# Tables loaded on change, a front part one round further ahead, and time blocks of 32 64 64 64 32 steps

**Profile.** The page is one execution under the profiler, slowest core; times in us unless marked ns, Lnnn a source line. Parts: engine busy times, 40 slices in busy tenths (PEclk is TensorE's granted clock), DMA queues, the critical chain, the costliest instruction groups (busy, mean ns, idle before and its releaser), DMA issues.

```text
span 889.3 us, 6571 instructions
## 1 busy us (share of the span) xinstructions
PE 523.9 (59%) x2064; PEld 344.0 (39%) x2064; DVE 373.8 (42%) x720; ACT 571.4 (64%) x778; POOL 173.7 (20%) x192
## 2 busy tenths in 40 slices
PE   5667475746406455832683656932658697878524
PEld 4556353524304333421452333521435355545201
DVE  1376355402458701157489111257792021611160
ACT  4862788849418774922894747822776879987334
POOL 0422302350111534012016050112031011000201
PEclk9877777767856987775797678975888889998657
DMA  8651110040130004031000040022000000000000
GB/s 266 261 160 41 53 54 1 1 106 0 36 71 1 1 0 106 1 76 31 1 0 1 0 106 1 1 68 50 0 1 1 0 12 1 1 1 0 12 0 13
DMA packets 22034, 34.13 MB, mean 38 GB/s; under 512 B 12008, under 2 KB 16624, under 8 KB 20976
## 3 DMA queue, kind: packets, MB, share of 16 engines
q1 hardware_dynamic: 22000, 33.72, 13.7%
HBM read 30.56 MB, written 3.15 MB: 38 GB/s over the span
## 4 chain that ended last, share of the span: by engine, by line
ACT 30%; PE 27%; DVE 24%; issue 11%; POOL 4%; DMA 2%; SPq 1%; POOLq 0%; DVEq 0%; ACTq 0%
ACT L1029 9%; PE psS L715 5%; PE psF L699 5%; ACT hid L1033 4%; DVE norm L1294 3%; DVE work L1297 3%; DVE R L1315 3%; ACT hS L896 2%; PE psM L748 2%; DVE zb L1265 2%; DVE H L1326 2%; DVE pbuf L1312 2%; DVE D L1319 2%; DVE D L1313 2%; PE psM L755 2%
## 5 line engine op out<-in xcount | busy, mean ns | idle before, releaser
L699 PE MATMUL psF<-h,we1s 128*128 128x512 f32 (+1 forms) x320 | 165.8, 611 | 87.7 <-ACT hid L1033 87.6
L1029 ACT ACT_TABLE_LOAD x160 | 205.3, 1283 | 2.8
L715 PEld LDWEIGHTS psS<-we2s,hid 128*128 128x128 f32 x1024 | 155.3, 221 | 82.7 <-issue 48.3
L715 PE MATMUL psS<-we2s,hid 128*128 128x128 f32 x1024 | 158.9, 306 | 15.8 <-ACT hid L1033 13.3
L1033 ACT ACTIVATE hid<-psF,col 128x512 f32<-128x512 f32 (+1 forms) x160 | 96.3, 602 | 69.7 <-PE psF L699 68.0
L699 PEld LDWEIGHTS psF<-h,we1s 128*128 128x128 f32 x320 | 64.5, 229 | 137.8 <-ACT hid L1033 101.1
L1632 POOL TENSOR_TENSOR QS<-H,work 128x512 f32<-128x512 f32 x32 | 46.9, 1470 | 279.9 <-DVE H L1326 195.7
L973 ACT ACTIVATE A<-ag 128x512 f32<-128x512 f32 x32 | 18.9, 621 | 95.8 <-DVE H L1326 95.8
L1339 DVE SCALAR_TENSOR_TENSOR acc<-psS,gate,acc 128x128 f32<-128x128 f32 x128 | 36.5, 342 | 85.6 <-PE psS L715 85.4
L553 PE MATMUL psB<-sq,C 128*128 128x512 f32 (+3 forms) x36 | 24.9, 784 | 69.2 <-ACT sq L875 69.2
L1326 DVE TENSOR_TENSOR_SCAN H<-A,D 128x576 f32<-128x576 f32 x32 | 44.3, 1385 | 22.9 <-ACT A L973 17.4
(11 more groups left out here) (197 smaller groups left out, 826.8 us busy)
## 6 DMA issues: line engine op xcount, KB each, us to landing
krep<-scratch_dram SPq DMA_DIRECT2D x24, 256.0 KB, 5.7
wrep<-scratch_dram SPq DMA_DIRECT2D x24, 256.0 KB, 5.7
hid<-fold_mats_dram SPq DMA_DIRECT2D x22, 256.0 KB, 6.1
we1s<-we_dram SPq DMA_DIRECT2D x1, 2048.0 KB, 10.8
we2s<-we_dram SPq DMA_DIRECT2D x1, 2048.0 KB, 15.3
krep<-scratch_dram SPq DMA_DIRECT2D x16, 128.0 KB, 2.8
wrep<-scratch_dram SPq DMA_DIRECT2D x16, 128.0 KB, 2.8
scratch_dram<-work SPq DMA_DIRECT2D x6, 256.0 KB, 2.0
```

The lines of the kernel that those rows point to most:

```text
L699: mm(bank[name][:, 0:ncols(w)], we1s[:, e, k * P:(k + 1) * P], h2[w % 2][:, 0:ncols(w)], start=True, stop=True).then_inc(s_hid_mm, 1)
L715: last = mm(bank[name][:, t * P:(t + 1) * P], hid[n % 2][:, k, t * P:(t + 1) * P], we2s[:, e, k, :], start=(k == 0), stop=(k == HT - 1))
L1029: nc.scalar.preload_act_table(ACT.Silu)
```

**Old kernel.**

| | before |
|---|---|
| median of 3 runs | 889.08 us (888.29 to 891.16) |
| profiled execution | 891.07 us, span 889.3 us |
| busy, share of the span | PE 523.9 us (59%), PEld 344.0 (39%), DVE 373.8 (42%), ACT 571.4 (64%), POOL 173.7 (20%) |
| mean granted TensorE clock | 0.781 of full speed |
| chain that ended last, by engine | ACT 30%, PE 27%, DVE 24%, issue 11% |

**Computes.**

```python
# layer 0, mixer: a gated delta rule, 16 heads of width 8
q = _l2norm(_depthwise_conv_silu(jax.nn.silu(x @ Wq.T + bq), conv_q, n_))
k = _l2norm(_depthwise_conv_silu(jax.nn.silu(x @ Wk.T + bk), conv_k, n_))
v = _depthwise_conv_silu(jax.nn.silu(x @ Wv.T + bv), conv_v, n_)
a = jax.nn.sigmoid(x @ Wa.T + ba)
bgate = jax.nn.sigmoid(x @ Wb.T + bb)
...
S_new = at * S - at * bt * outer_Sk_k + bt * outer_v_k
ot = jnp.einsum('bhd,bhde->bhe', qt, S_new)
...
# layer 0, feed-forward: 8 experts of 512 hidden units, top 2 (all are computed, the gate is zero for the rest)
logits = jax.nn.silu(xt @ rw1 + rb1) @ rw2 + rb2
...
h = jax.nn.silu(jnp.einsum('nd,edh->enh', xt, we1) + be1[:, None, :])
eo = jnp.einsum('enh,ehd->end', h, we2) + be2[:, None, :]
y = xt + jnp.einsum('ne,end->nd', w, eo)
...
# layer 1, mixer: projection, causal convolution, state-space mix with normalised decays (chunks of 64)
y = _ssd(xh, A, CHUNK)
...
# layer 1, feed-forward: W_exp, 9 butterfly stages, gelu, 9 butterfly stages, W_con
h = butterfly(h, up_weights, D_HIDDEN)
h = jax.nn.gelu(h + up_bias, approximate=False)
h = butterfly(h, down_weights, D_HIDDEN)
```

**Patch.**

1. ScalarE keeps the name of the table that is loaded and loads one only when the next function needs another.
2. The blocks have 32, 64, 64, 64, 32 steps.
3. The front is started in round r for block r+3 (layernorm to first tap), and its convolution, norms, key products and `solve` are done in round r for block r+2, one round ahead of its chunks. The prologue takes in the first part of block 2 and the `solve` of block 1. `route` and its exponential move to the end of the round before.
4. For this, buffers are doubled or split: `krep` and `wrep` are two halves of 32 steps each, `qn` and `XV` two each, `A9` 2 to 4, `H` 3 to 4; `u` shares `ssdb`, no longer `zb`; `p` is laid out by halves of 32 steps.
5. The loads of the expert weights are issued from ScalarE, no longer from SyncE's queue. The steps are placed in other slots.

```diff
-TWS = [32, 32, 64, 64, 64]
+TWS = [32, 64, 64, 64, 32]
...
-        krep = sb("krep", P, DH, COLS)
-        wrep = sb("wrep", P, DH, COLS)
+        krep = [sb(f"krep{i}", P, DH, HC) for i in range(2)]
+        wrep = [sb(f"wrep{i}", P, DH, HC) for i in range(2)]
...
-        A9 = [sb(f"A9{i}", P, NB * DH, CH + 1) for i in range(2)]
+        NA = 4
+        A9 = [sb(f"A9{i}", P, NB * DH, CH + 1) for i in range(NA)]
...
-        NH_ = 3
+        NH_ = 4
...
+            held = [None]
+
+            def table(kind):
+
+                if held[0] != kind:
+                    held[0] = kind
+                    if kind == LN_EXP:
+                        nc.scalar.preload_act_table_set(LN_EXP)
+                    else:
+                        nc.scalar.preload_act_table(kind)
...
                 c = ncols(w)
-                nc.scalar.preload_act_table(ACT.Silu)
+                table(ACT.Silu)
                 act.wait_ge(s_hid_mm, n + 1)
...
             def spread_solved(w):
...
-                if w > 0:
-                    sp.wait_ge(s_prod_done, chunks(w)[0])
-                else:
-                    sp.wait_ge(s_mod_mm, 1)
-                for d in range(DH):
-                    sp.dma_start(wrep[d::DH, :, 0:n], scratch[w, 1, :, 0:n].rearrange("(h e) n -> h e n", e=DH)).then_inc(s_wrep_in, 16)
+                for i, h in enumerate(halves(w)):
+                    if h > 1:
+                        sp.wait_ge(s_prod_done, CPH * (h - 1))
+                    elif h == 1:
+                        sp.wait_ge(s_mod_mm, 1)
+                    for d in range(DH):
+                        sp.dma_start(wrep[h % 2][d::DH, :, :], scratch[w, 1, :, i * HC:(i + 1) * HC].rearrange(
+                            "(h e) n -> h e n", e=DH)).then_inc(s_wrep_in[h % 2], 16)
...
             convolve(1)
+            carry_hf(2)
+            carry(2)
+            ln(("front", 2))
             for i in range(len(chunks(0))):
                 chunk(0, i)
+            for g in range(4):
+                couple(1, g)
+            ln(("moe", 0))
+            solve(1)
+            route(0)
...
                 if r > 0:
                     mix_expert(r - 1, EXPERTS - 2)
-                if r < W:
-                    route(r)
+                if n < W:
+                    convolve(n)
                 if r > 0:
                     mix_expert(r - 1, EXPERTS - 1)
                     experts_branch(r - 1)
-                if o < W:
-                    solve(o)
...
+                for k in range(4):
+                    for i in range(k * step, (k + 1) * step):
+                        chunk(o, i)
+                    if r < W:
+                        mix_expert(r, k)
...
+                if m_ < W:
+                    carry_hf(m_)
+                    ln(("front", m_))
+                    carry(m_)
...
+                if n < W:
+                    solve(n)
...
+                if o < W:
+                    route(o)
```

More of the change, by code:

```diff
@@ L81, in mixed, with nrows, pairs @@
     return EXPERTS * sum(tiles(i) for i in range(w)) + (e * tiles(w) if e else 0)
+def nrows(w):
+    return NB * len(halves(w))
+def pairs(n):
+    return sum(len(halves(w)) == 2 for w in range(n))
 def finished(w):
@@ L94, in ln_order @@
 def ln_order():
-    order = [("front", 0), ("front", 1), ("moe", 0)]
-    for m in range(W + 1):
-        v = [v for v in finished(m - 1)] if m > 0 else []
+    order = [("front", 0), ("front", 1), ("front", 2), ("moe", 0)]
+    for r in range(W + 1):
+        v = [v for v in finished(r - 1)] if r > 0 else []
         if v:
             order.append(("ssd", v[0]))
-        if m + 2 < W:
-            order.append(("front", m + 2))
+        if r + 3 < W:
+            order.append(("front", r + 3))
+        if r + 1 < W:
+            order.append(("moe", r + 1))
         if v:
             order.append(("ffn", v[0]))
-        if m + 1 < W:
-            order.append(("moe", m + 1))
     return {key: i for i, key in enumerate(order)}
@@ L164, in program @@
         brS = sb("brS", P, COLS)
-        work = sb("work", P, 4, COLS)
-        qn, kn, XV, XK = (work[:, i, :] for i in range(4))
+        qn = [sb(f"qn{i}", P, COLS) for i in range(2)]
+        kn = sb("kn", P, COLS)
+        XX = sb("XX", P, 3, COLS)
+        XV = [XX[:, 0, :], XX[:, 2, :]]
+        XK = XX[:, 1, :]
         cpd = XK
@@ L401, in bt, with rows, hbt, by_half @@
             return ap.rearrange("p (b t) -> p b t", b=NB)
+        def rows(ap):
+            return ap.rearrange("p (r t) -> p r t", t=HALF)
+        def hbt(ap):
+            return ap.rearrange("p (h b t) -> p h b t", b=NB, t=HALF)
+        def by_half(ap):
+            return ap.rearrange("p b (h t) -> p h b t", t=HALF)
         def bci(ap):
@@ L775, in _ @@
                 project(1, i)
-            fold(3)
-            fold(4)
+            center(("front", 2))
+            variance(("front", 2))
+            fold(2)
             square_sums(1)
-            for i in range(5, STAGES):
+            for i in range(3, 6):
                 fold(i)
+            for g in range(4):
+                key_products(1, g)
+            for i in range(6, STAGES):
+                fold(i)
+            for i in range(5):
+                project(2, i)
             attn_out(0)
@@ L784, in _ @@
             router(0)
-            for g in range(4):
-                key_products(1, g)
+            logits(0)
             pe.wait_ge(s_we1_in, 16)
@@ L791, in _ @@
                 v = vs[0] if vs else None
-                n, o = r + 2, r + 1
-                for e in range(EXPERTS):
-                    for q in range(4):
-                        if r < W:
[L796 to L803, removed]
+                o, n, m_ = r + 1, r + 2, r + 3
@@ L804, in _ @@
+                for s in range(4 * EXPERTS):
+                    e, q = s // 4, s % 4
+                    if r < W:
+                        first(r, e, q)
+                    if e > 0 and r < W:
+                        second(r, e - 1, q)
+                    elif e == 0 and 0 < r:
+                        second(r - 1, EXPERTS - 1, q)
+                    if r < W:
+                        if s == 2:
                             gate_rows(r)
-                        if (e, q) == (1, 1) and r < W:
+                        if s == 3:
@@ L831, in _ @@
[L831 to L851, removed]
@@ L852, in _ @@
-                        if o < W:
[L853 to L863, removed]
+                    if s == 5 and r > 0:
+                        experts_back(r - 1)
@@ new lines, in _ @@
+                    if n < W:
+                        if s == 6:
+                            square_sums(n)
+                        if s in (12, 13):
+                            key_products(n, s - 12)
+                        if s in (18, 19):
+                            key_products(n, s - 16)
+                    if v is not None:
+                        if s == 7:
+                            center(("ssd", v))
+                        if s == 8:
+                            variance(("ssd", v))
+                        if s == 10:
+                            ssd_in(v)
+                        if s == 26:
+                            ssd_out(v)
@@ new lines, in _ @@
+                    if m_ < W:
+                        if s == 16:
+                            center(("front", m_))
+                        if s == 17:
+                            variance(("front", m_))
+                        if s == 22:
+                            project(m_, 0)
+                            project(m_, 1)
+                        if s == 23:
+                            project(m_, 2)
+                            project(m_, 3)
+                        if s == 24:
+                            project(m_, 4)
@@ new lines, in _ @@
+                    if o < W:
+                        hs = halves(o)
+                        if s == 15 and len(hs) > 1:
+                            attn_out(hs[0])
+                        if s == 22:
+                            attn_out(hs[-1])
+                        if s == 24:
+                            center(("moe", o))
+                        if s == 25:
+                            variance(("moe", o))
+                        if s == 27:
+                            router(o)
@@ new lines, in _ @@
+                    if v is not None:
+                        if s == 28:
+                            center(("ffn", v))
+                        if s == 29:
+                            variance(("ffn", v))
+                    if s == 30 and o < W:
+                        logits(o)
+                    if v is not None:
+                        if s == 30:
+                            ffn_up(v, 0)
+                            ffn_up(v, 1)
+                        if s == 31:
+                            ffn_up(v, 2)
+                            ffn_up(v, 3)
+                            ffn_down(v)
@@ L880, in ln_scale @@
                 k = ln_tile(key)[2]
```

(161 more changed lines are left out.)

260 lines of the change are left out of this document (86 added, 174 removed).

**Outcome.** New time over old: 0.8198, so faster.

The changed kernel takes 729.69 us (median of 4 runs, 728.28 to 730.59) against 890.05 us (888.29 to 891.16) of the kernel before in the same comparison: ratio 0.8198, 95% interval 0.8178 to 0.8219. It is 160 us faster.

A forecast was written before the change was run, and what follows sets the result against it. No engine is full; one chain hopping between engines in their fixed orders bounds the kernel. 889 - 60 - 96 + 30 + 20 = 783 us, then 30 us off for the blocks: 753, rounded to 750; 8 in 10 between 695 and 805.

The forecast's parts named there:

- both main mechanisms: On the chain between engines: fewer ScalarE table loads, 60 us, and the solve with its way through DRAM leaving it, 96 us.
- deeper buffers: Chunks: doubling `A9` and `H` loosens them a little; no time of its own in the sum.
- a loss of 50: Prologue and rounds: 30 us for the longer prologue and 20 us given back for moved work.
- Table loads: `hidden` on ScalarE: 82 us of loads in the chain, about a quarter left, so about 60 us leave.
- Solve and way through DRAM: Start of four rounds: VectorE's solve and the wait until the first chunk, 24 us a round, leave the chain: 96 us.
- 20 us given back: Rounds: moved convolution, norms and solve must still fit; chunks and TensorE's matmuls show instead, costing 20 us.
- Prologue: Before the rounds: takes over block 2's first part and block 1's solve and norms, 64 steps wide, costing 30 us.
- Blocks: Last round of experts, 98 us for 64 steps, is now for 32; round 1 takes 64: 30 us gained.
- Tail: End of the kernel: its 67 us have no experts ahead to save and stay.
- The way to a slower kernel: In-order engines wait for early-placed steps, prologue grows 100 us or more, rounds stay chained through convolution: about 900 us; slower 0.03.

**Why the prediction was right, and which of its terms were off.**

The forecast was 750 us, between 695 and 805, and faster with a chance of 0.96. Measured: 729.69 us. The direction, the range and both main mechanisms hold; every term of the sum but the tail was mis-sized, and that the forecast came within 20 us is in part luck. One way from the old kernel to the new, run by run: table loads 48 us, new blocks 21, deeper buffers 7, the moved front with all that goes with it 24, the early solve 61, some 160 us in all. The forecast gave 60, 30, next to nothing, a loss of 50 (30 for a longer prologue, 20 for the moved work) and a gain of 96. Of these the loss of 50 us, which came out as a gain of 24, is the largest miss; the solve, forecast 35 us too high, and the loads and blocks, 21 us too high together, offset most of it.

**The main cause.** Two things together make the 160 us. The first is the order: with the front and the solve of a block one round ahead of its chunks, VectorE no longer stands 56 us for the solve's way through DRAM and 85 us for the key products (which the solve needs). With tables, blocks and the deeper chunk buffers already in the old order the kernel took 814.1 us; the whole change takes 729.7, so the new order and what changed with it (split buffers, other slots, the weights' loads on another queue) are worth 84 us on top of them. Of that, 61 us are the solve alone: the changed kernel with only the solve moved back to the start of the round took 790.3 us. The second is the table loads, which stood on ScalarE ahead of each of the 160 activations of `hidden`: loading on change alone took the old kernel from 889.2 to 841.4 us, and loading at each call again took the changed one from 729.7 to 812.3. The two interact, so their shares can't be added freely.

**Table loads, forecast 60 us.** They gave 48 us in the old order. The method was to take the share that `hidden`'s loads have of the chain that ended last, 82 us, and leave a quarter in. The count was about right: ahead of `hidden` 30 of 160 loads stay in the old order and 26 in the new (of all 218, 74 and 71), each where another function has come between. What failed is that the rest of the chain's share would come off whole: with 144 loads gone, `hidden` waited 166 us for its matmul and not 70. In the new order 170 more loads cost 83 us. The Trainium skill, "ScalarE: Activation LUTs", section "What ACT_TABLE_LOAD costs", gives about 1283 ns for a load plus a drain of about 1380 ns for every switch to another set. The trace agrees with the first figure and not with the second: see the last section.

**Solve and way through DRAM, forecast 96 us.** The place was right, the size was not: 61 us, about 15 us in each of four rounds with chunks, not 24. Two things are missing between the two. With the solve late but the spread in halves, solve and wait take 77 us in VectorE's row over the four rounds (10.3 us of solving for a block of 64 steps and 8.2 for the last one, 9.1 to 9.9 us of waiting), where the old kernel took 25 to 26 us for a block of 64 steps; so some 19 of the 96 us go to the halves and to the shorter last block, whenever the solve is done. Of the 77 us, 16 cost nothing: the likely reason is that TensorE and ScalarE go on with the experts meanwhile, which was not tried apart. The sum took the whole hole in VectorE's row for the loss. (The 24 us that it read there leave out the first microsecond of the solve, which begins at 228.8 us.)

**20 us given back for the moved front: wrong in sign.** I took the moved convolution, norms and key products as work that must now fit in the rounds. But moving them took a wait away too, and with the longer prologue included it was a gain of 24 us. From the old order with tables, blocks and buffers (814.1 us) to the new order with a late solve (790.3 us) 24 us were won. Between the traces of the late solve and of the old order with tables and blocks (spans 786.9 and 818.0 us) the prologue grew by 46 us and the tail by 7, and the rounds fell by 84 us, the 7 us of the buffers included. Which of its parts did so, the front's lead, the new slots, the earlier routing, the halves of `krep` and `wrep`, or the weights' loads on another queue, was not tried apart; VectorE's wait for the key products in the rounds, 68 us in the old order with tables and blocks, is gone in the changed kernel and in the one with the late solve too, which points to the lead.

**Prologue, forecast 30 us more.** It is 48 us more, of which 15 go with the blocks: with the old blocks in the new order it ended at 136.5 us. In the timeline of after:

```profile
97.81 1.36 DVE L1374 TENSOR_TENSOR_SCAN H<-A,D 128x576 f32<-128x576 f32 x1
...
120.06 0.62 POOL L1626 TENSOR_SCALAR ag<-ag 128x512 f32<-128x512 f32 x1 [30.51 <-ACT bg L976]
...
121.22 4.60 POOL L1686 TENSOR_TENSOR QS<-H,qn 128x512 f32<-128x512 f32 x4
```

The last scan of block 0 ends at 99.2 us, but GpSimd reads its states only from 121.2 us: ahead of them in its list stand the gates of block 2, which wait for ScalarE's projections of block 2 (L976), and these stand behind all the folds. The chain that ended last runs through this wait (start and length in us):

```profile
89.54 30.47 issue
```

So some 22 us of the 48 are a wait that the order of the prologue makes. Later in it, VectorE solves block 1 (137.0 to 147.4 us) ahead of the routing of block 0, and ScalarE waits 5.3 us for that routing ahead of the first `hidden`. Both are read from the trace, and not tried.

**Blocks, forecast 30 us.** 20.6 us in the old order, 3 us or nothing in the new one, where the old blocks took 732.8 us. The forecast counted the shorter last round of experts (60 us against 97 before) and neglected the longer prologue and round 0, 15 and 18 us in the new order, which pay for it.

**Tail.** Forecast to stay; 70.0 us before, 71.8 after.

**The way to a slower kernel** needed a prologue 100 us longer and rounds still chained through the convolution. The prologue took half of that, and the convolution at the start of a round costs VectorE no wait of note.

**What to carry to other kernels.**

Take the share that a load or a wait has of the chain for more than its removal will give: here 82 us of loads in the chain gave 48. What it is worth depends on the rest too: outside the prologue the table loads cost 0.25 us for each us of load in the old order, and 0.34 in the new one, where other waits were gone. In kernels where each engine runs a fixed list, look for the engine's longest waits on a result that was started in the same round, and start its producers a round earlier; here the whole change, table loads and blocks included, took 212 us out of the rounds for 48 us in the prologue. Read the prologue's lists again after such a shift, as one step for a later block can stand ahead of the step that everybody waits for.

**What the runs showed of the hardware.**

**A switch of tables cost 1.3 us, and a repeated load the same.** In the timeline of ScalarE before, the same set is loaded again and again; start and length in us, then the operation:

```profile
155.62 1.28 ACT L1029 ACT_TABLE_LOAD   x1
156.92 0.47 ACT L1033 ACTIVATE hid<-psF,col 128x256 f32<-128x256 f32 x1
```

After, the set does change, from Silu to logarithm and exponential and back:

```profile
357.89 0.69 ACT L1085 ACTIVATE hid<-psF,col 128x512 f32<-128x512 f32 x1 [1.96 <-PE psF L730]
358.60 1.28 ACT L911 ACT_TABLE_LOAD   x1
359.89 0.23 ACT L1060 ACTIVATE ls<-ls 128x32 f32<-128x32 f32 x1
...
362.21 1.28 ACT L913 ACT_TABLE_LOAD   x1
363.51 0.69 ACT L1085 ACTIVATE hid<-psF,col 128x512 f32<-128x512 f32 x1
```

The activation before the load ends at 358.58 us, the load starts at 358.60 and the next activation at 359.89. Nothing comes on top of the 1.28 us. The Trainium skill, "ScalarE: Activation LUTs", section "What ACT_TABLE_LOAD costs", adds a drain of about 1380 ns to each switch. That does not show in this case, and the measurement decides. And the engine doesn't skip a load of the set that it holds: the 160 loads of `hidden` before took 1283 ns each.

**VectorE's instructions get longer beside GpSimd.** Denser rounds bring the two together. The same scan of 128x576 takes 1.36 us alone and up to 2.3 us where it begins while a GpSimd instruction runs; VectorE of after:

```profile
162.21 1.36 DVE L1374 TENSOR_TENSOR_SCAN H<-A,D 128x576 f32<-128x576 f32 x1
...
171.96 2.30 DVE L1374 TENSOR_TENSOR_SCAN H<-A,D 128x576 f32<-128x576 f32 x1
```

GpSimd of after at the second of these times:

```profile
171.34 1.71 POOL L1658 TENSOR_TENSOR XX<-zb,bg 128x512 f32<-128x512 f32 x1
```

The GpSimd instruction ends at 173.05 us and the scan at 174.26, 1.21 us later. The same holds for all ten scans of after that took longer than 1.36 us: each begins while a GpSimd instruction runs, and ends 1.21 or 1.22 us after that instruction does. A scan that had begun before the GpSimd instruction (272.57 against 273.38 us) took 1.36 us. Over all 32 scans the mean went from 1385 ns before to 1552 ns after, and VectorE's busy time rose from 373.8 to 384.3 us for nearly the same instructions. It is a shift as much as a loss: the taps of the convolution, which ran beside GpSimd before, fell from a mean of 985 to 770 ns (41.3 to 31.5 us in all). The Trainium skill, "SBUF — State Buffer", section "SBUF: two separate sides", says that a VectorE operation with two inputs in SBUF and a GpSimd operation that reads SBUF share a port pair as an exclusive lock, and that whichever starts first has it for its whole instruction. The lengthened scans agree with that.

**The granted clock rose with the denser work.** Taken from rounds with the same blocks, and so the same experts: with tables and blocks alone, in the old order, TensorE was busy 89 us of round 1's 149 at a granted clock of 0.81; with the whole change 85 of 109 us at 0.89, and with the solve late again 89 of 129 us at 0.85. Over the whole kernel the mean clock went from 0.781 to 0.835. TensorE's busy time fell by 35 us for the same 2064 matmuls, but that is not the order's: 31 of the 35 us were there with the table loads alone (493.0 us), and with tables and blocks in the old order it was 487.0 us against 488.5 of the changed kernel. How much of the 160 us comes through the clock was not separated.
